# A chain of four graph networks: the residual x kept in PSUM at three block ends, normalising in three pieces, one mask moved

### What does this kernel compute?

```python
x = _layernorm(x + L0(x, edges, edge_features))   # message passing, then attention: nodes + attn @ Wo.T + bo
x = _layernorm(x + L1(x, src, dst))               # 12-head graph attention, relu(agg + res)
x = _layernorm(x + L2(x, edges))                  # two single-head convolutions, the second ends in agg + b2
x = _layernorm(x + L3(x, edges))                  # 4-head convolution, then out = layernorm(conv2) + (h1 @ Wr2 + br2)
```

### Which lines change?

At the ends of the first and the third block, and at the last, ScalarE copies x into the two PSUM banks that take the final product (`lay_x`), and the product, with its bias row, is accumulated on it. VectorE's statistics read the banks. At the first and the third end ScalarE copies the sum from PSUM back to x once the variance is out (`summed_x`), and VectorE waits for that before it normalises. At the last end VectorE's last step adds from the banks directly. All three inner block ends normalise x in pieces of 384, 256 and 128 columns in place of two of 384, and the transposes wait piece by piece. The out-projection goes to G in place of A[2:4], the second convolution's products to A[0:2] in place of A[2:4], and banks that are accumulated on are first written by a matmul on zeros (`zeroed`) in place of filler where ScalarE doesn't write them whole. The first mask and the bf16 identity are made after the attended heads. Filler counts change with it.

```diff
+PIECE_AT = [0, 3, 5]
...
+            def rows_onto(banks, name):
+                for half in range(2):
+                    add_row(banks[half], name, half * HALF, HALF, stop=True, open_group=True)
...
-                keep_warm(G[0], 2 * W_PROB if b == 0 else W_PROB // 2)
+                keep_warm(A[0], 2 * W_PROB if b == 0 else 0)
...
                     pe.wait_ge(sem("score_shift"), 2)
-                    first_rows(A[2:4], "bo", 0, HALF)
+                    pe.wait_ge(sem("x_laid"), 2)
+                    rows_onto(G, "bo")
...
-            late_project(U_WO, A[2:4], (hid_high, hid_low), "out_proj", ready=
+            late_project(U_WO, G, (hid_high, hid_low), "out_proj", ready=
...
             def x_transposes(n):
...
-                keep_warm(filled, W_BLOCK + (2, 5, 0)[n])
+                keep_warm(A[0], W_BLOCK + (0, 5, -3)[n])
                 for half in range(2):
-                    pe.wait_ge(sem("x_ready"), 2 * n + half + 1)
                     for c in range(HC):
+                        if half * HC + c in PIECE_AT:
+                            pe.wait_ge(sem("x_ready"), 3 * n + PIECE_AT.index(half * HC + c) + 1)
...
-                keep_warm(filled, W_COPY)
+                if n == 0:
+                    keep_warm(A[0], W_COPY)
+                else:
+                    zeroed(A[2:4])
...
             terms(hidT, "c2", c1_out)
-            convolve(U_C2, A[2:4], hidT, "c2")
+            pe.wait_ge(sem("x_laid"), 4)
+            rows_onto(A[2:4], "c2b")
+            convolve(U_C2, A[0:2], hidT, "c2")
             for half in range(2):
                 pe.wait_ge(sem("conv_h"), CONV_H["c2"] + half + 1)
-                pe.matmul(A[half][:, 0:HALF], alphaT4[:, 0, :], h_nat[:, half * HALF:(half + 1) * HALF],
-                          start=True, stop=False)
-                add_row(A[half], "c2b", half * HALF, HALF).then_inc(sem("c2_agg"), 1)
+                pe.matmul(A[2 + half][:, 0:HALF], alphaT4[:, 0, :], h_nat[:, half * HALF:(half + 1) * HALF],
+                          start=False, stop=True, skip_group_check=True).then_inc(sem("c2_agg"), 1)
...
+            pe.wait_ge(sem("x_laid"), 6)
             second_residual(0, ["high"], range(6))
...
+            def lay_x(banks):
+                for half in range(2):
+                    act.copy(banks[half][:, 0:HALF], x[:, half * HALF:(half + 1) * HALF]).then_inc(sem("x_laid"), 1)
+
+            def summed_x(banks, n):
+                act.wait_ge(sem("ln_var"), n + 1)
+                for half in range(2):
+                    act.copy(x[:, half * HALF:(half + 1) * HALF], banks[half][:, 0:HALF]).then_inc(sem("x_summed"), 1)
...
+            lay_x(G)
...
+            summed_x(G, LAYERS)
             copy_actT(2 * LAYERS + 4)
...
             copy_actT(2 * LAYERS + 6)
+            act.wait_ge(sem("x_ready"), 6)
+            act.wait_ge(sem("zeroed"), 2)
+            lay_x(A[2:4])
             late_high(U_G1 + 2)
...
-            copy_h(A[2:4], HALF, 1, "c2")
+            copy_h(A[0:2], HALF, 1, "c2")
+            act.wait_ge(sem("x_laid"), 4)
+            summed_x(A[2:4], LAYERS + 2)
             late_high(U_R2 + 3)

             high_copies(2 * LAYERS + 8, G, act_high, "actT_psum", "act_high")
...
             late_high(U_R2)
+            act.wait_ge(sem("deep_low"), 2)
+            lay_x(A[2:4])
             copy_h(T, HALF, 0, "g2")
...
             late_low(U_WO + 2)
-            v.tensor_copy(identb[:, :], ident[:, :]).then_inc(sem("identb"), 1)
...
-            edge_mask(mask1, cnt)
             for b in range(2):
                 v.wait_ge(sem("attn_psum"), b + 1)
...
+            def normalised_pieces():
+                for a, b in zip(PIECE_AT, PIECE_AT[1:] + [KC]):
+                    normalise(x[:, a * P:b * P], x[:, a * P:b * P]).then_inc(sem("x_ready"), 1)
...
                     v.wait_ge(sem(name), half + 1)
-                    s = slice(half * HALF, (half + 1) * HALF)
-                    step(v.tensor_tensor(x[:, s], banks[half][:, 0:HALF], x[:, s], ALU.add))
-                    half_stats(half, x[:, s], D)
+                    half_stats(half, banks[half][:, 0:HALF], D)
...
                 row_stats(n)
-                for half in range(2):
-                    s = slice(half * HALF, (half + 1) * HALF)
-                    normalise(x[:, s], x[:, s]).then_inc(sem("x_ready"), 1)
-
-            low_copies(0, G, hid_high, hid_low, "attnT_high", "attnT_low")
+                v.wait_ge(sem("x_summed"), summed)
+                normalised_pieces()
+
+            v.tensor_copy(identb[:, :], ident[:, :]).then_inc(sem("identb"), 1)
+            edge_mask(mask1, cnt)
+            low_copies(0, A[2:4], hid_high, hid_low, "attnT_high", "attnT_low")
...
-            v.wait_ge(sem("r2_proj"), 1)
-            step(v.tensor_tensor(x[:, 0:HALF], A[2][:, 0:HALF], x[:, 0:HALF], ALU.add))
...
-                step(v.scalar_tensor_tensor(x[:, s], norm[:, s], rstd[:, 0:1], x[:, s], ALU.mult, ALU.add))
-                if half == 1:
-                    v.wait_ge(sem("r2_proj"), 2)
-                    step(v.tensor_tensor(x[:, s], A[3][:, 0:HALF], x[:, s], ALU.add))
+                v.wait_ge(sem("r2_proj"), half + 1)
+                step(v.scalar_tensor_tensor(x[:, s], norm[:, s], rstd[:, 0:1], A[2 + half][:, 0:HALF],
+                                            ALU.mult, ALU.add))
                 half_stats(half, x[:, s], D)
```

More of the change, by code:

```diff
@@ L452, in keep_warm, with zeroed @@
                     pe.matmul(bank_[:, :], warm[:, 0:P], warm[:, :], start=True, stop=True)
+            def zeroed(banks):
+                for bank_ in banks:
+                    pe.matmul(bank_[:, :], warm[:, 0:P], warm[:, :], start=True, stop=True
+                              ).then_inc(sem("zeroed"), 1)
             def arrived(u, j):
@@ L499, in late_products @@
             def late_products(u0, bank_, parts_, chunks, half, w, passes=("high", "low"), ready=None, ks=None,
-                              stop=False, after_rows=False):
+                              stop=False, after_rows=False, laid=False):
                 high, low = parts_
@@ L517, in late_products, with late_project @@
                             pe.matmul(bank_[:, 0:w], high[:, k, :], wh,
-                                      start=(k == 0 and not after_rows), stop=False)
-                            mm = pe.matmul(bank_[:, 0:w], high[:, k, :], rounded(wl, w), start=False, stop=False)
+                                      start=(k == 0 and not after_rows), stop=laid, skip_group_check=laid)
+                            mm = pe.matmul(bank_[:, 0:w], high[:, k, :], rounded(wl, w), start=False, stop=laid,
+                                           skip_group_check=laid)
                         else:
                             mm = pe.matmul(bank_[:, 0:w], low[:, k, :], wh, start=False,
-                                           stop=(stop and k == chunks - 1))
+                                           stop=(stop and k == chunks - 1) or laid, skip_group_check=laid)
                 return mm
-            def late_project(u0, banks, parts_, done, row=None, at=0, ready=None, more=None):
+            def late_project(u0, banks, parts_, done, row=None, at=0, ready=None, more=None, laid=False):
                 for half in range(2):
                     mm = late_products(u0, banks[half], parts_, KC, half, HALF, ready=ready if half == 0 else None,
-                                       stop=row is None, after_rows=row is None)
+                                       stop=row is None, after_rows=row is None, laid=laid)
                     if row is not None:
@@ L779, in _ @@
                     cc = half * HC + c
-                    mm = pe.transpose(G[half][:, c * P:(c + 1) * P], norm[:, cc * P:(cc + 1) * P], ident[:, :])
+                    mm = pe.transpose(A[2 + half][:, c * P:(c + 1) * P], norm[:, cc * P:(cc + 1) * P],
+                                      ident[:, :])
                 mm.then_inc(sem("attnT_psum"), 1)
-            late_project(U_WO, A[2:4], (hid_high, hid_low), "out_proj", ready=
-                         lambda which, k: pe.wait_ge(sem("attnT_" + which), k // HC + 1) if k % HC == 0 else None)
+            late_project(U_WO, G, (hid_high, hid_low), "out_proj", ready=
+                         lambda which, k: pe.wait_ge(sem("attnT_" + which), k // HC + 1) if k % HC == 0 else None,
+                         laid=True)
             def x_transposes(n):
-                banks, filled = (G, A[2]) if n == 2 else (T, A[0] if n == 1 else G[0])
+                banks = G if n == 2 else T
                 if n == 2:
                     first_rows(T, "g1b", 0, 512, stop=True)
-                keep_warm(filled, W_BLOCK + (2, 5, 0)[n])
+                keep_warm(A[0], W_BLOCK + (0, 5, -3)[n])
                 for half in range(2):
-                    pe.wait_ge(sem("x_ready"), 2 * n + half + 1)
                     for c in range(HC):
```

(45 more changed lines are left out.)

### Where does the old version spend its time?

How to read it: one execution, slowest core, us unless ns; L and a number is a source line. 1 busy time by engine, 2 the same in 40 slices (tenths; PEclk the granted TensorE clock), 3 DMA queues, 4 the chain that set the end, 5 groups by cost and what they waited for, 6 DMA issues and landing times.

```text
span 245.1 us, 3552 instructions
## 1 busy us (share of the span) xinstructions
PE 234.1 (95%) x1306; PEld 187.4 (76%) x1306; DVE 202.3 (83%) x415; ACT 137.8 (56%) x209; POOL 35.6 (15%) x34
## 2 busy tenths in 40 slices
PE   7999999999999999999998999989999999999990
PEld 3567997799879987985795959956665579999880
DVE  0898997869986998799999789979976578879674
ACT  4287686779973989315573844773356333861200
POOL 4000000650065006500000000000000000092000
PEclk9999999999999999999999999999999999999997
DMA  7999999896979399999819754063063005700001
GB/s 250 406 337 394 366 420 417 349 362 227 396 302 338 133 360 420 410 416 406 342 51 408 315 196 192 0 231 134 0 261 128 0 0 193 323 0 4 0 0 64
DMA packets 12609, 58.53 MB, mean 239 GB/s; under 512 B 2663, under 2 KB 3114, under 8 KB 12458
## 3 DMA queue, kind: packets, MB, share of 16 engines
q1 hardware_dynamic: 12562, 58.30, 61.5%
q10 hardware_dynamic: 30, 0.00, 0.0%
HBM read 57.83 MB, written 0.47 MB: 238 GB/s over the span
## 4 chain that ended last, share of the span: by engine, by line
PE 48%; DVE 22%; issue 17%; ACT 6%; POOL 5%; DVEq 0%; POOLq 0%
PE bank L479 10%; DVE nodes L1501 5%; PE bank L452 4%; PE bank L517 3%; PE bank L519 3%; POOL lows L428 3%; DVE highs L1533 3%; PE bank L917 3%; PE bank L667 3%; PE bank L521 3%; PE bank L657 3%; PE bank L655 3%; DVE stats L1366 2%; ACT act_parts L1101 2%; DVE norm L1382 2%
## 5 line engine op out<-in xcount | busy, mean ns | idle before, releaser
L1354 DVE TENSOR_TENSOR lows<-ring,highs 128x1536 fp32r<-128x1536 f32 x24 | 47.5, 2010 | 0.7 <-ACT highs L1025 0.6
L1025 ACT CAST highs<-ring 128x1536 fp32r<-128x1536 f32 x30 | 42.9, 1482 | 5.6 <-DMA ring<-in_stream 5.6
L422 POOL TENSOR_TENSOR rstd<-mv,mhalf 128x1 f32<-128x1 f32 x9 | 5.0, 551 | 196.1 <-DVE mv L1373 196.1
L655 PE MATMUL bank<-highs,act_parts 128*128 128x384 f32 x96 | 32.9, 343 | 0.1
L657 PE MATMUL bank<-lows,act_parts 128*128 128x384 f32 x96 | 32.3, 336 | 0.0
L452 PE MATMUL bank<-warm 128*128 128x512 bf16 x92 | 24.7, 404 | 1.3 <-POOL warm L403 1.3
L479 PE MATMUL bank<-ring,actT 128*128 128x384 f32 x72 | 25.0, 496 | 0.0
L428 POOL TENSOR_TENSOR lows<-ring,highs 128x1536 fp32r<-128x1536 f32 x6 | 20.8, 3474 | 9.3 <-DVE act_parts L1472 5.6
L479 PEld LDWEIGHTS bank<-ring,actT 128*128 128x128 f32 x72 | 13.4, 193 | 9.4 <-issue 1.6
L667 PE MATMUL bank<-highs,act_parts 128*128 128x384 f32 x108 | 20.4, 338 | 0.0
L667 PEld LDWEIGHTS bank<-highs,act_parts 128*128 128x128 f32 x108 | 18.7, 188 | 0.3 <-issue 0.3
(11 more groups left out here) (261 smaller groups left out, 484.2 us busy)
## 6 DMA issues: line engine op xcount, KB each, us to landing
ring<-in_stream SPq DMA_DIRECT2D x65, 768.0 KB, 7.1
ring<-in_edge SPq DMA_DIRECT2D x2, 768.0 KB, 8.6
region<-in_att SPq DMA_DIRECT2D x1, 1024.0 KB, 4.5
att_c<-in_att SPq DMA_DIRECT2D x1, 768.0 KB, 8.8
pair<-in_att SPq DMA_DIRECT2D x1, 768.0 KB, 8.4
region<-in_att SPq DMA_DIRECT2D x1, 768.0 KB, 6.4
ring<-in_edge SPq DMA_DIRECT2D x1, 640.0 KB, 10.9
x<-in_x SPq DMA_DIRECT2D x1, 384.0 KB, 3.1
```

Source lines behind the costliest of these rows:

```text
L655: pe.matmul(bank_[:, 0:HALF], high, highs_r[:, b:b + HALF], start=opens and k == 0, stop=True, skip_group_check=True)
L1025: act.copy(highs_r[:, u], ring[:, u]).then_inc(sem("weight_high"), 1)
L1354: v.tensor_tensor(lows_r[:, u], ring[:, u], highs_r[:, u].bitcast(F32), ALU.subtract).then_inc(sem("weight_low"), 1)
```

### How long did it take before?

| what | before |
|---|---|
| median of 3 runs | 247.41 us (246.53 to 248.05) |
| the profiled execution's own time | 246.92 us |
| its span in the trace | 245.1 us |
| busy TensorE / VectorE / ScalarE / GpSimd | 95% / 83% / 56% / 15% |
| mean granted TensorE clock | 0.995 |
| chain that ended last, by engine | TensorE 48%, VectorE 22%, issue 17%, ScalarE 6%, GpSimd 5% |

### What was predicted before the run?

At the block ends the kernel was taken as a single chain, so what leaves it leaves the span. First end 1.05, third 0.5 and last 0.6 us sum to 2.15 us, giving 245.3 us, range 244.0 to 246.8.

### Did it help?

New time over old: 0.9892, so faster.

The change takes the median from 247.25 us to 244.59 us (4 runs each). The ratio is 0.9892, with a 95% interval of 0.9856 to 0.9928, so the gain lies between 1.8 and 3.6 us. The profiled execution took 244.93 us, with a span of 243.1 us: 2.0 us less than before, in the span as in its own time. Ratios leave out slow executions; among all the runs here that is one of the first experiment, at 249.04 us. The experiments' times are set against 247.05 us, the median of 23 runs of the kernel before.

A forecast was written before the change was run, and what follows sets the result against it.

The forecast's parts named there:

- the moved mask: Ahead of the attended heads: moving the mask and identity copy behind them frees 0.45 us of VectorE's time.
- First end: End of the first block: mask, adds and waiting gained, less the copies of x back, net 1.05 us.
- adds and waiting: First end: without both adds the statistics follow the projection directly, saving another 0.95 us.
- ScalarE's copies back: First and third end: two copies of x after the variance, 0.9 us beside GpSimd's 0.7 us, cost 0.3 us each end.
- The pieces counted as nothing: Middle end: only the pieces change; ScalarE's second copy is already held by its first, so nothing was counted.
- Third end: End of the third block: two adds (1.2 us) and two bias rows go, less costs put back, net 0.5 us.
- the two bias rows: Third end: the rows return ahead of the second convolution, costing 0.26 us.
- The weight cast: Third end: ScalarE's 1.48 us cast queues behind the copies back and delays the copies at 194.07 us to about 193.55.
- Last end: At the last end the add of 0.56 us goes, 0.6 us with its handover.
- just in time: Last end: the product that the removed add needed is done just in time; no separate size given.
- The way to slower: After the third end: shortened filler halves TensorE's clock, the 4.5 us half projection doubles, ending near 249.8 us; slower chance 0.07.

The follow-up runs named there:

- the first experiment: The change with mask and identity put back ahead of the attended heads and x normalised in two halves: 245.49 us against 247.05 us, ratio 0.9945.

### Why the prediction held, and where it missed

**Main cause: the sum of x formed in PSUM, with the adds off the chain.** Forecast were 2.15 us, of which the moved mask was to give 0.45. Measured were 2.66 us between medians (1.8 to 3.6) and 2.0 us in the traces. The outcome held likeliest, a change within 1% (0.57), was just missed: the kernel is 0.7 to 1.4% faster. With the sum in PSUM alone (mask back ahead of the heads, x normalised in two halves) the kernel gained 1.76 us in the trace, and took 245.49 us against 247.05 us. With the mask and the pieces alone it gained 0.34 us in the trace, and its time couldn't be told from before (246.96 us). The mask's 0.46 us and the sum's 1.76 us, less the 0.12 us that the pieces cost, make 2.10 us, against 2.00 us in the trace of the whole change. That trace reached its first variance 0.11 us later, counted from VectorE's last weight split ahead of the heads, than two others whose projection there is the same (10.73 against 10.62 us).

**The mask moved behind the attended heads: right.** Forecast 0.45 us. VectorE was the engine that the heads waited for, and they came 0.46 us sooner in every kernel that had the mask behind them.

**First end: right.** The forecast was 1.05 us with the mask, from 0.45 us for the mask and 0.95 us of adds and waiting, less 0.3 us for ScalarE's copies back; these terms make 1.10. Normalising began 0.93 us sooner in the trace of the change, and 1.04 us sooner with two halves put back, which doesn't have the 0.11 us named above. The copies cost 0.35 us: 1.29 us from variance to normalising, against 0.94 us without them. The 0.9 us of copies beside 0.7 us of GpSimd, from which the 0.3 was taken, would give 0.2.

**The pieces counted as nothing: wrong, by 0.12 us.** The forecast for the middle end looked at the transposes and ScalarE only, and no term was set down for the pieces at the first end. The third piece lengthens VectorE's normalising from 0.87 to 1.06 us, and behind it on VectorE stand its weighings, which multiply a later convolution's weights by its attention vectors. After the first end they hold VectorE's first step on the next block's logits, by 0.09 us; 0.06 us of this is left at the middle normalising. After the middle end TensorE waits for their result, another 0.06 us. No gain in time is seen on the other side. With two halves put back, the lead over the kernel with pieces grew by 0.12 us between the first and the third end; with mask and pieces alone, the lead over the kernel before shrank by 0.15 us there. This rests on traces alone; the times are too wide to show it.

**Third end: the sum right, two of its steps wrong.** Forecast 0.5 us. From the start of the second convolution's products to the variance 1.32 us were saved; the two bias rows ahead of the products cost 0.42 us, not 0.26; the copies back cost 0.35 us, not 0.3. That leaves 0.55 us. The weight cast that was to hold up ScalarE's copies of the transposes held nothing: those copies start 0.59 us after the transposes (192.16 to 192.75 us), as they did before (0.58 us), the cast being all but done. When the cast stood ahead of the variance again, without the copies back, that distance was 0.55 us. A delay forecast in error made up for costs set too low, so this sum is near by luck.

**Last end: right.** Forecast 0.6 us. From the first fused step to the last normalising 4.22 us became 3.62 us. The second fused step reads the product's bank without a wait, just in time as forecast.

**The way to slower didn't occur in the changed kernel.** The filler was shortened, and the mean granted clock was 0.992 to 0.999 in its four runs (0.992 in the profile, 0.995 before). It isn't ruled out for this filler: with the sum in PSUM alone, at the same filler counts, four of ten runs had a mean granted clock of 0.987 and took 246.88 to 249.04 us, the other six 245.21 to 245.49 us. Where the clock fell in them wasn't traced.

### What carries over to other kernels?

An add of a residual right behind a product is worth taking into PSUM when it ends the chain and another engine has idle time ahead of the product to lay the residual down: here each such end gained 0.54 to 0.65 us net, at 0.9 us of ScalarE's idle time. Count what the move puts back on the chain: a copy out again and a bias row ahead of the product took back 0.35 and 0.42 us. Before cutting an instruction into pieces for its reader, look at what its own engine does next.

### What did the runs show of the hardware?

VectorE's normalising of 128x384 took 677 ns from PSUM and 479 ns from SBUF. For 128x128 it was 402 and 343 ns, so each further column took 1.07 ns from PSUM and 0.53 ns from SBUF. Copying the sum back with ScalarE, two copies of 0.43 us each in sequence, cost about as much on the chain as it saved: without the copies normalising began 0.35 us sooner after the variance, of which 0.08 us or less was left at the last end. The Trainium skill (VectorE: DVE Perf Modes, "Why PSUM operands drop a tier") says that a PSUM operand limits fp32 to the slowest of VectorE's modes, since PSUM has one read port for it; the two measured durations agree with it, and so do the two times for a further column.

Cutting a pass into three instead of two cost 0.19 us (1.06 against 0.87 us) for the same 768 columns.

VectorE's last weight split ahead of the attended heads started between 132.04 and 132.95 us in six profiles, though none of the six kernels changes what VectorE does before it. Differences of a few tenths can be read only from a point behind it; what moves that point wasn't traced.
